# TensorE products as two tiles of 128 by 64 side by side

### Which function is being tuned?

```python
# layer 0
x = x + conv2d(sign(group_norm(x)), weight)              # 3x3, 64 -> 64
# layer 1
h = einsum('oc,bchw->bohw', w_in, group_norm(x))         # 64 -> 256 channels: the mixture
hf = rfft2(patches of 8x8 of h) * fft_params             # the spectrum and its gains
h = depthwise_conv3x3(irfft2(hf), w_dw)                  # back to pixels, then 9 taps
x1, x2 = split(h, 2)
x = x + einsum('oc,bchw->bohw', w_out, gelu(x1) * x2)    # 128 -> 64: the projection
```

### Which lines change?

Each of `conv_pairs`, `spectrum`, `mix` and `pixels` issues two matmuls in place of one, each with 64 columns of the weights and writing 64 partitions of the output. In `mix` a matmul is now 128 deep: the weights w_in are laid out as two blocks with zeros beside them, so that one pixel row of the pair meets zeros.

```diff
-        w_in_sb = sb("w_in_sb", [128, 2 * HID])
+        w_in_sb = sb("w_in_sb", [128, 2, 2 * HID])
...
 # conv_pairs
                 for dx in range(3):
-                    nc.tensor.matmul(bank, w_conv[:, 128 * dx:128 * dx + 128], signs[:, row:row + PAIRS, dx:dx + W],
-                                     start=(dx == 0), stop=False)
+                    for half in range(2):
+                        at = 128 * dx + 64 * half
+                        nc.tensor.matmul(bank[64 * half:64 * half + 64], w_conv[:, at:at + 64],
+                                         signs[:, row:row + PAIRS, dx:dx + W], start=(dx == 0), stop=False)
...
 # spectrum
                 for r in range(PAIRS):
-                    last = nc.tensor.matmul(side[:, 128 * r:128 * r + 128], turned[:, r, :], to_spectrum,
-                                            start=True, stop=True)
+                    for half in range(2):
+                        last = nc.tensor.matmul(side[64 * half:64 * half + 64, 128 * r:128 * r + 128],
+                                                turned[:, r, 64 * half:64 * half + 64], to_spectrum, start=True, stop=True)
...
 # mix
                 for i in range(2):
                     for p in range(2):
-                        last = nc.tensor.matmul(mixed_h[:, p, i, :], spectra[64 * p:64 * p + 64, n % 2, 2 * q + i, :],
-                                                w_in_sb[64 * p:64 * p + 64, :], start=True, stop=True)
+                        for half in range(2):
+                            last = nc.tensor.matmul(mixed_h[64 * half:64 * half + 64, p, i, :],
+                                                    spectra[:, n % 2, 2 * q + i, 64 * half:64 * half + 64],
+                                                    w_in_sb[:, p, :], start=True, stop=True)
...
 # pixels
                 for r in range(4):
-                    last = nc.tensor.matmul(bank[:, r, :], filtered[:, u % UNITS, 2 * (r % 2) + r // 2, HID * c:HID * c + HID],
-                                            to_pixels, start=True, stop=True)
+                    for half in range(2):
+                        at = HID * c + 64 * half
+                        last = nc.tensor.matmul(bank[64 * half:64 * half + 64, r, :],
+                                                filtered[:, u % UNITS, 2 * (r % 2) + r // 2, at:at + 64],
+                                                to_pixels, start=True, stop=True)
...
 # the weights
+    w_in = a["L1_conv_w_in"].T
-        "w_in": np.concatenate([a["L1_conv_w_in"].T] * 2, 0),
+        "w_in": np.block([[w_in, np.zeros_like(w_in)], [np.zeros_like(w_in), w_in]]),
```

More of the change, by code:

```diff
@@ L423, in _ @@
             sp.dma_start(w0_sb, w0).then_inc(conv_weights, 16)
-            for dst, src in ((pick_sb, pick), (fft_sb, fft), (w_out_sb[:, :], w_out), (w_in_sb[:, :], w_in),
+            for dst, src in ((pick_sb, pick), (fft_sb, fft), (w_out_sb[:, :], w_out), (w_in_sb[:, :, :], w_in.rearrange("c (p h) -> c p h", p=2)),
                              (w_dw_sb[:, :, :], w_dw.rearrange("(c p) t -> p c t", p=HID)), (w_band_sb[:, :], w_band),
```

### What did one profiled run look like?

How to read it: one execution, slowest core, us unless ns; L and a number is a source line. 1 busy time by engine, 2 the same in 40 slices (tenths; PEclk the granted TensorE clock), 3 DMA queues, 4 the chain that set the end, 5 groups by cost and what they waited for, 6 DMA issues and landing times.

```text
span 896.4 us, 18702 instructions; the slowest of 8 cores (892.0 to 896.4 us)
## 1 busy us (share of the span) xinstructions
PE 859.1 (96%) x6831; PEld 525.3 (59%) x6831; DVE 819.2 (91%) x812; ACT 695.5 (78%) x1027; POOL 720.3 (80%) x376
## 2 busy tenths in 40 slices
PE   0989999999999999999999999999999999999996
PEld 0347665665666666566656665666566665666641
DVE  0564999998999999999999999999999999999998
ACT  4867887876878888887878788777787787788762
POOL 0000699997999999999999999999898988888875
PEclk9999999999999999999999999999999999999998
DMA  9999879899899989989898999878788888888865
GB/s 190 228 212 194 208 175 205 205 206 221 190 217 210 222 195 215 215 202 208 202 220 188 205 212 205 211 179 186 175 200 189 200 199 193 207 197 205 195 150 120
DMA packets 134494, 178.23 MB, mean 199 GB/s; under 512 B 19508, under 2 KB 102020, under 8 KB 134404
## 3 DMA queue, kind: packets, MB, share of 16 engines
q1 hardware_dynamic: 134116, 176.91, 88.8%
q10 hardware_dynamic: 288, 0.13, 0.1%
HBM read 26.06 MB, written 16.78 MB: 48 GB/s over the span
## 4 chain that ended last, share of the span: by engine, by line
DVE 49%; PE 36%; SPq 6%; issue 5%; DMA 3%; ACT 1%; ACTq 0%; DVEq 0%
DVE sums L1137 34%; PE sums L929 9%; PE fresh L914 8%; PE mixed_h L891 6%; DVE second L1137 5%; DVE gate L1137 5%; SPq L385 3%; DVE moments L1095 3%; PE side L873 2%; PE mixed_h L914 2%; PE side L961 2%; DMA band<-plane 2%; DVE mixed_h L1137 2%; PE sums L846 1%; SPq L418 1%
## 5 line engine op out<-in xcount | busy, mean ns | idle before, releaser
L1137 DVE SCALAR_TENSOR_TENSOR sums<-plane,w_dw_sb,sums 128x1024 f32<-128x1024 f32 (+1 forms) x558 | 593.4, 1104 | 10.7 <-PE sums L929 2.9
L496 POOL TENSOR_TENSOR filtered<-copied_h,gains 128x1024 f32<-128x1024 f32 x121 | 284.4, 2373 | 33.6 <-ACT copied_h L639 28.7
L929 PE MATMUL sums<-band,diagonals 128*32 128x512 f32 (+2 forms) x2064 | 218.9, 564 | 3.8 <-DMA band<-plane 3.5
L914 PE MATMUL fresh<-sq,filtered 128*128 128x128 f32 x1216 | 174.1, 286 | 0.0
L914 PEld LDWEIGHTS fresh<-sq,filtered 128*128 128x128 f32 x1216 | 147.2, 191 | 45.1 <-issue 44.2
L512 POOL TENSOR_TENSOR gate<-second,gate 128x1024 f32<-128x1024 f32 x63 | 149.2, 2368 | 8.6
L639 ACT COPY copied_h<-mixed_h 128x1024 f32<-128x1024 f32 x121 | 121.5, 1004 | 44.6 <-PE mixed_h L891 44.6
L503 POOL TENSOR_TENSOR second<-product,second 128x1024 f32<-128x1024 f32 x63 | 150.2, 2384 | 3.6 <-DVE second L1137 3.6
L891 PE MATMUL mixed_h<-w_in_sb,spectra 64*128 64x256 f32 x1024 | 145.2, 402 | 0.9 <-DVE filtered L1110 0.9
L891 PEld LDWEIGHTS mixed_h<-w_in_sb,spectra 64*128 64x128 f32 x1024 | 88.2, 186 | 87.1 <-issue 79.3
L929 PEld LDWEIGHTS sums<-band,diagonals 128*32 128x32 f32 (+1 forms) x2064 | 61.8, 109 | 130.4 <-issue 125.0
(11 more groups left out here) (105 smaller groups left out, 881.7 us busy)
## 6 DMA issues: line engine op xcount, KB each, us to landing
band<-plane SPq DMA_DIRECT2D x756, 130.0 KB, 3.0
band<-plane SPq DMA_DIRECT2D x240, 129.8 KB, 2.9
X<-in_x SPq DMA_DIRECT2D x64, 256.0 KB, 6.0
result<-X SPq DMA_DIRECT2D x56, 256.0 KB, 3.9
stat_x<-in_x SPq DMA_DIRECT2D x16, 256.0 KB, 6.4
band<-in_x SPq DMA_DIRECT2D x16, 256.0 KB, 7.2
result<-X SPq DMA_DIRECT2D x14, 128.0 KB, 2.5
X<-plane SPq DMA_DIRECT2D x12, 130.0 KB, 2.4
```

The lines of the kernel that those rows point to most:

```text
L496: nc.gpsimd.tensor_tensor(filtered[:, u % UNITS, :, :], copied_h[:, u % 2, :, :], gains[:, :].unsqueeze(1).broadcast_to([128, 4, 2 * HID]) ...
L914: last = nc.tensor.matmul(bank[:, r, :], filtered[:, u % UNITS, 2 * (r % 2) + r // 2, HID * c:HID * c + HID], to_pixels, start=True, stop= ...
L929: last = nc.tensor.matmul(rows[QUAD * g:QUAD * g + QUAD, 0:there], diagonals[0:deep, 4 * dx + g, :], copies[0:deep, g, 4 * q:4 * q + there ...
L1137: nc.vector.scalar_tensor_tensor(out=goes, in0=window(n, c, tap, row, rows), scalar=w_dw_sb[:, c, tap:tap + 1], in1=there, op0=ALU.mult, o ...
```

### What were the times without the change?

| | before |
|---|---|
| median of three runs | 898.84 us |
| the profiled execution, its span | 898.23 us, 896.4 us (slowest core) |
| TensorE matmul (PE) busy | 859.1 us, 96%, 6831 instructions |
| TensorE weight load (PEld) busy | 525.3 us, 59%, 6831 instructions |
| VectorE (DVE) busy | 819.2 us, 91% |
| GpSimd (POOL) busy | 720.3 us, 80% |
| ScalarE (ACT) busy | 695.5 us, 78% |
| mean granted TensorE clock of the cores | 0.995 to 0.999 |

### Faster or slower?

Run time went up by 6.4%.

| | after |
|---|---|
| median of four runs | 956.78 us (955.80 to 958.15) |
| before, in the same comparison | 898.86 us |
| ratio to before | 1.0638, 95% interval 1.0609 to 1.0668 |
| TensorE matmul (PE) busy | 918.8 us, 96%, 10607 instructions |
| VectorE (DVE) busy | 820.6 us, 86% |

What follows compares the result with a forecast made beforehand. TensorE was taken to bound the steady steps. Mixture +106 us, pixels giving back 10 us and convolution 3 us summed to +93 us; some 15 us taken off gave 976 us, range 940 to 1030 us.

Steps and rivals of the forecast that it cites:

- the prediction's way to a dearer result: In the mixture and other narrow stages: the many short matmuls might be held up by their weight loads; no size given.
- That TensorE has nowhere to hide the time: In the steady steps: TensorE's stages stand end to start, matmuls busy for 96%, so added length cannot be hidden.
- The mixture at about 1.9 us: Each mixture call: twice the projection's columns, 1.07 us becomes about 1.9 us, two calls in 64 strips, +106 us.
- spectrum: The spectrum stage: same shape as the projection, so its time hardly moves.
- convolution: The convolution's pairs, 0.81 us: may lose some 0.05 us of exposed weight load in each of 64 strips, 3 us.
- The 15 us taken off: Off the sum: longer runs of pairs may hide loads better, and VectorE's own waits may overlap; some 15 us.
- Pixels -10 us: The pixel calls: 0.99 us becomes about 0.95 us, the projection's columns, giving back 10 us over 256 calls.
- The prediction's rival, a price of changing tile shapes with free zeros, near 840 us: Mixture's 0.22 us, pixel call's 0.14 us excess are shape-change price; all gone, zeros free: 0.9 us per step; faster 0.04.

### Why it is slower, and where the prediction was off

**The main cause, shown.** The mixture streams twice the columns per pair of tiles. Before, a call was four matmuls of 256 columns, 64 deep, two at a time; after, it is eight of 256 columns, 128 deep with zeros in half of the depth, still two at a time. Its stage, from its start to the start of the next, goes from 1.07 us to 1.72 us in the first call and 1.77 us in the second, +1.35 us in a step of 12.85 us. With the mixture changed alone the kernel takes 986.47 us against 900.87 us; with the mixture alone put back in the changed kernel it takes 905.44 us in place of 956.78 us. It is not the number of instructions: as eight matmuls in four quarters of the array, without zeros, a call takes 1.02 us. Nor do the loads hold the matmuls up, the prediction's way to a dearer result: the first call takes exactly twice the projection's 0.86 us for twice its columns, with 16 load records against the projection's 4.

**That TensorE has nowhere to hide the time: right.** The prediction said that TensorE's stages stand end to start and that whatever they gain in length reaches the end. The differences of the stages add up to +1.02 us per step, and close to 60 such steps make the measured 58 us. In the chain of work that ended last, TensorE's share goes from 36% to 85%, and VectorE's busy share falls from 91% to 86% at the same 820 us.

**The mixture at about 1.9 us: the term that was put too high.** The prediction took it as twice the projection, which stood at 0.95 us. Those 0.95 us held some 0.09 us of a change of tile shape, from the projection's 128 by 64 to the mixture's 64 by 128, which streaming does not double. With the same shape behind it the projection lasts 0.86 us. So the term is +1.35 us per step where +1.66 us was put, 20 us less over 64 strips. All terms over 64 strips, in us:

| term | put | measured stage difference x 64 |
|---|---|---|
| mixture | +106 | +86 |
| pixels | -10 | -10 |
| spectrum | 0 | -1 |
| convolution | -3 | -8 |
| projection | 0 | -6 |
| turn | 0 | +4 |
| sum | +93 | +65 |
| deduction | -15 | |
| kernel | 976 | 956.78, +58 |

**The 15 us taken off: partly luck.** No row gives this figure. It made up for half of the 28 us by which the sum was too high, and so the predicted 976 us lies only 19 us above the measured time, with the 58 us that the kernel lost in place of the stages' 65 us. Where those 7 us went was not traced. Of the two reasons for the deduction, that a longer run of matmuls hides its loads better has the right sign, but what is saved is a change of shape at the end of the stage. The other, that VectorE's own waits overlap, was not measured; its waits for the projection grew from 10.9 to 64.1 us in all.

**Pixels -10 us: right in the sum, by luck.** The prediction took 0.99 us for each of the four pixel calls of a step and put 0.95 us, the projection's time. But before, only the two calls behind the mixture took 0.99 us; the two behind the spectrum took 1.79 us together. After, the calls take 0.98, 0.88 and 1.75 us for two: 0.11 of the 0.16 us gained come from the call between the mixture and the spectrum, which now have its own shape. The convolution gains 0.12 us per step where 0.05 us was put, a figure from no row, and the projection 0.09 us where nothing was put.

**The prediction's rival, a price of changing tile shapes with free zeros, near 840 us.** The zeros are not free. The price of a change of shape is real: making the spectrum alone whole tiles again inside the changed kernel adds two changes and 0.36 us per step, 978.13 us in place of 956.78 us, though whole spectrum tiles among whole neighbours took only 0.89 us against 0.87 us. The Trainium skill, in "TensorEngine Tiling (Array Packing)", Tiling Modes, Key Properties, states that changing the tiling mode, not just the tile, drains TensorE; the trace agrees with a price, 0.10 us on the way to whole tiles and, for the whole-tile stage until the next narrow one starts, 0.21 us. The price stands on both sides of a boundary. The narrow stage ahead of whole tiles grew from 0.88 to 0.98 us. A whole pixel call right behind the mixture took 0.99 us before, one behind whole tiles 0.90 us. A narrow stage pays less at its start: 0.05 us for the mixture behind the taps (1.77 against 1.72 us). The runs speak against 840 us even without the zeros. With the mixture as before and the other three as tiles of 128 by 64, TensorE's busy time fell by 11.7 us and the kernel still took 905.44 us, with VectorE busy for 97% from 100 to 700 us and with new waits for row copies. A kernel with one shape throughout and no zeros was not run.

**Depth does not shorten a matmul.** Before, two tiles side by side with 512 f32 columns to stream in each took 1.07 us 64 deep and 256 outputs wide in all (the mixture), and 0.95 us 128 deep and 128 wide in all (the projection), both with another shape behind them: half the depth is not half the time. The Trainium skill has the same in "TensorE: Matmul & The Clock Gate", Why this matters for your kernels: a single matmul of small depth takes as long as one of full depth, and the gain lies in tiles running at once. Before, the two 64-deep tiles that ran at once each worked on a pixel row of their own; after, two tiles still run at once, but half of the depth of each meets zeros.

### What carries over to other kernels?

Count a TensorE stage in columns that tiles side by side must stream one after another; padding the depth with zeros to get a uniform tile shape costs as much as real data, here 0.65 us on 1.07 us. Keeping neighbouring stages in one tile shape was worth 0.1 to 0.2 us at each boundary while TensorE set the end. A stage's length read from a trace therefore holds the changes of shape ahead of it and behind it: take them off before scaling it. Where another engine is as full, the same saving can be worth nothing: the narrow tiles of the other three stages saved 28 to 30 us with the long mixture, and nothing with the short one.

### What did the runs show that was not expected?

With the mixture put back and the rest narrow, the kernel was slower than before by 0.2 to 0.7% (95% interval), with less work on TensorE. A step without a wait took 12.70 us in place of 12.85 us, but steps with waits took up to 19.59 us. In its chain of work that ended last, the issuing of copies on SyncE's queue (SPq) takes 18%, against 6% before; this is part 4 of its page:

```profile
PE 36%; DVE 32%; SPq 18%; DMA 6%; issue 5%; ACT 2%; ACTq 0%; DVEq 0%
```

One such issue takes 0.59 to 0.66 us in most entries of the chain from 400 to 460 us. One wait for a row copy was 4.58 us long; TensorE's timeline, and the windows (length, busy us by engine, PEclk, DMA share, GB/s) of that stretch:

```profile
205.19 5.47 PE L936 MATMUL sums<-band,diagonals 128*32 128x512 f32 x32 [4.58 <-DMA band<-plane]
210.59 1.13 PE L895 MATMUL mixed_h<-w_in_sb,spectra 64*128 64x256 f32 x8
```

```profile
200.00:210.00 10.00, 5.42 (x30) 1.72 (x32) 5.68 (x6) 4.07 (x5) 7.70 (x4) 0.66 1.09 210
210.00:220.00 10.00, 10.00 (x128) 7.20 (x120) 8.39 (x9) 7.87 (x13) 4.47 (x3) 1.00 1.03 235
```

The 0.66 is a mean of two levels. TensorE stood idle from 200.61 us on. In shorter windows the granted clock is 0.99 from 201 to 203 us and 0.50 (1.2 GHz) from 203 to 209 us, through the rest of the wait and most of the taps, which take 5.40 us in place of 3.15 us; from 210 us it is 1.00 (2.4 GHz) again. So one late copy costs this core some 6.8 us here, 4.58 us of wait and 2.25 us of slower taps. Why the copies come later in relation to TensorE's taps with these tiles than before was not tried, and stays open. The waits of SyncE's queue for ScalarE's planes, the source of the copies, are a hint: 75.1 us in all with the full change, 45.4 us before, and 20.2 us here. Of these three the queue has the least slack where the step is shortest, which fits a queue that is close to its own limit but does not show it.
